# A fused perceiver layer on one core: VectorE's work in the drain thinned or handed to ScalarE, and the drain's lists rewritten

## The chip, the cores and the metric

One of the eight cores of a Trainium2 chip runs the whole program; the others are idle. The metric is the device time of one execution in microseconds (us). Five engines work side by side and synchronize by semaphores: TensorE (PE) multiplies, VectorE (DVE) and ScalarE (ACT) read and write PSUM and SBUF, GpSimd (POOL) does small SBUF work and issues the indexed DMAs, and SyncE (SP) issues the other DMAs. Each engine executes its own list strictly in the order in which it stands in the program, so an instruction that waits holds up everything behind it on that engine.

## The reference: what is computed

The input `x` has 32 batches of 64 rows of 128 numbers, the context 32 batches of 128 rows. Three blocks follow each other, each added to `x`:

```
x = x + cross_attention(layernorm(x), context)           # 16 heads of 64, logits clipped to +-11, softmax, Wo, bo
x = x + attention_block(layernorm(x))                     # inside: LN, phi = elu(x proj)+1, causal linear attention,
                                                          # num / (den + 1e-6), wo; then LN, gelu(h w1 + b1) w2 + b2
x = x + ffn(layernorm(x))                                 # 8 experts, argmax of x gate_w + gate_b + expert_bias;
                                                          # y = relu(x w1[e] + b1[e]) w2[e] + b2[e]
```

All of it is fp32.

## The kernel before, in words

**Pairs and stages.** The 32 batches are taken as 16 pairs (`NG`) of 128 rows, and a pair goes through five stages that run at the same time on different pairs: `xf` (cross attention up to scores and values), `xb` (its heads and output projection), `sc` (features, scores and values of the linear attention), `lb` (its heads and output projection) and `f` (the feed-forward with gelu, then the last layernorm and the gate's logits). `LAGS` says how many steps each stage is behind. `steps` emits the first steps, a loop over middle steps, and the last ones. After step 15 the pairs 11 to 15 (`p11` to `p15`) are still in flight. What is left of them is **the drain**: on each engine a list written out by hand, one call per piece of work. It ends with the routing of the last rows and gives way to the expert tiles.

**PSUM.** There are eight banks, `bank0` to `bank7`. A *chunk* such as `(LB, ("heads", 0), p12)` is one use of a bank: PE fills it (semaphore `bank_filled`), and DVE or ACT drains it (`bank_drained`). In the drain the dictionary `drain` says which bank each chunk takes and in which order; PE may not fill a bank before its last user has drained it.

**The drain's pieces, by pair.** On PE: `l_scores`, `l_av` (fills the four `heads` chunks), `turn` (transposes the divided heads), `out_projection`, then `f_inputs`, `f_up`, `f_down`, `r_inputs`, `r_gate`. `keep_busy(n, ...)` puts n products of the identity in a bank nobody reads, ahead of a piece that waits. On DVE: `divide_heads` (lines 1333, 1334 and 1337: the denominators plus 1e-6, the reciprocals, one product of four heads by their reciprocals), `l_mask` (1324), `l_phi` (1310), `l_finish` (1354, then the row statistics 1343, 1345, 1228), `l_normalise` and `r_normalise` (1234), `affine_out` (1297, `f_t` from the transposed rows), `f_finish` (1382, 1384, statistics), `r_turned` (1395), `r_logits` (1399). On ACT: `l_exp` (1047, 1051), `l_values` (1005), `l_turned` (1034), `f_gelu` (1057). On POOL: `split` (1782, 1784), the `rstd` powers (1759), `add_b2` (1798) and `scatter` (1840), which writes the finished rows of a pair to the places of their experts in the DRAM tensor `slots`.

**Routing.** Experts are chosen in three batches of pairs (`BATCHES`: 0 to 10, 11 to 14, and 15). `route_choose(n)` (1420 to 1425) finds the expert of each row on DVE, `rank(n)` (740, 741) counts on PE, `route_slots(n)` (1438 to 1456) gives each row its slot, and POOL scatters it. `tiles_of_first_batch` computes which expert the first four tiles (`EARLY`) belong to; `tiles_of_rest` (1512 to 1472, with `tile_rows` in it) and `tile_experts` do so for the other 19.

**Expert tiles.** 23 tiles (`MT`) of 128 slots follow. For each, SP loads the rows (`load_slots`, lines 468 and 471), PE transposes them (`e_z`, 919), DVE copies the transposed rows (`e_inputs`, 1699), ACT copies the expert's `w1` (`e_first`, 1176), PE multiplies (`e_up`, 927, into two banks `hA` and `hB`), ACT takes relu of `hA` (1166) and DVE of `hB` (1706), PE multiplies again (`e_down`, 934), DVE adds what is to be added (`e_finish`), and POOL writes the rows out. PE's order is `e_z(n+1)`, `e_up(n)`, `e_down(n-1)`. The row numbers of tiles 4 and later are known only after `tile_rows`, and SP reads them (`rows_known`) only then; it also waits until all scatters have landed (`rest_written`).

## Time and profile before

| what | before |
|---|---|
| median of 3 runs (lowest, highest) | 543.2 us (542.6, 544.26) |
| the profiled execution's own time | 547.75 us |
| its span, first to last instruction | 546.0 us |
| what lies around the span in that execution | 1.75 us |
| mean granted TensorE clock | 0.985 of full |
| busy in the span: PE, DVE, ACT, POOL | 512.2, 396.1, 335.4, 131.0 us |

The times of single instructions below are of the profiled execution, in us from the start of its span. In its rows a product in fp32 counts as two matmuls and a transpose as one. "Idle before" is the time for which the engine had nothing to do just ahead of that row, with what ended it. Since matmuls overlap, a row's own length is more than the distance to the next row's start, and the distance is what a piece costs in a busy list.

### The profile page before, as it was taken

The page shows a single profiled execution, that of the slowest core. Times are in us where ns is not written, and L with a number is a line of the kernel's source. Part 1 is how long each engine was busy: PE and PEld are TensorE (multiplying, and loading weights), DVE is VectorE, ACT ScalarE, POOL GpSimd, SP SyncE. Part 2 cuts the span into 40 slices and gives each one's busy share as a digit, 9 for nine tenths or more (in the row PEclk, how much of TensorE's full clock was granted, in tenths as well). Part 3 has the DMA queues.
Part 4 walks back from the last instruction along what each step waited for, and adds up shares of the span by engine and source line. Part 5 has one row for each costly group of instructions (what it writes and reads, how often), then busy time and mean ns, then how long its engine had stood idle before and what let it go on. Part 6 is the DMA issues. An engine that isn't in the chain of part 4 may idle for free.

```text
span 546.0 us, 17160 instructions
## 1 busy us (share of the span) xinstructions
PE 512.2 (94%) x6040; PEld 453.0 (83%) x6040; DVE 396.1 (73%) x1327; ACT 335.4 (61%) x633; POOL 131.0 (24%) x210
## 2 busy tenths in 40 slices
PE   4698999999999999999999999999999998879995
PEld 4595778897989898989898988889888886768994
DVE  2466756876887778778876887788767887757773
ACT  1356547647974797489648865877587483214662
POOL 5200302212131212121211121121211144342554
PEclk9999999999999999999999999999999998987998
DMA  7933303303030302031103200330000710532430
GB/s 227 315 89 99 98 0 99 98 2 98 2 99 3 98 23 76 0 96 57 40 0 96 88 8 0 96 96 4 1 1 2 204 41 32 176 88 73 106 87 11
DMA packets 39533, 38.63 MB, mean 71 GB/s; under 512 B 2514, under 2 KB 35593, under 8 KB 39480
## 3 DMA queue, kind: packets, MB, share of 16 engines
q1 hardware_dynamic: 37760, 34.60, 22.3%
q0 software_dynamic: 1632, 3.30, 2.2%
q8 instruction: 33, 0.54, 0.4%
q14 instruction: 20, 0.16, 0.1%
q10 hardware_dynamic: 88, 0.03, 0.0%
HBM read 15.81 MB, written 22.56 MB: 70 GB/s over the span
## 4 chain that ended last, share of the span: by engine, by line
PE 82%; DVE 7%; issue 4%; ACT 2%; POOL 2%; DMA 2%; SPq 0%; POOLq 0%; DVEq 0%
PE bank L576 14%; PE bank L578 12%; PE bank L577 11%; PE bank L645 9%; PE bank L627 7%; PE bank L636 5%; PE bank L927 4%; PE bank L934 3%; PE bank L699 3%; PE bank L683 3%; PE bank L717 2%; PE bank L570 2%; PE bank L710 2%; DMA qk_t<-in_L_xattn_Wkv_dram 2%; PE bank L499 1%
## 5 line engine op out<-in xcount | busy, mean ns | idle before, releaser
L1016 ACT ACTIVATE t_hi<-bank 128x512 fp32r<-128x512 f32 x64 | 37.8, 598 | 51.3 <-PE bank L578 50.1
L1303 DVE TENSOR_TENSOR t_lo<-bank,t_hi 128x512 fp32r<-128x512 f32 x64 | 43.2, 689 | 22.3 <-ACT t_hi L1016 21.3
L1310 DVE SCALAR_TENSOR_TENSOR qk_t<-bank,l_parts 128x512 f32<-128x512 f32 x64 | 43.5, 687 | 21.1 <-ACT l_parts L1051 20.5
L1319 DVE TENSOR_SCALAR clipped<-bank 128x512 f32<-128x512 f32 x64 | 43.8, 684 | 16.3 <-PE bank L578 16.0
L1005 ACT ACTIVATE x_parts<-bank 128x512 f32<-128x512 f32 x64 | 37.3, 594 | 25.4 <-PE bank L578 25.4
L1047 ACT ACTIVATE l_parts<-bank 128x512 f32<-128x512 f32 x64 | 38.1, 596 | 17.8 <-PE bank L578 16.5
L627 PE MATMUL bank<-x_parts 128*64 128x65 f32 x1024 | 43.7, 227 | 3.1 <-DVE o_x L1337 2.5
L627 PEld LDWEIGHTS bank<-x_parts 128*64 128x64 f32 x1024 | 35.0, 137 | 12.1 <-DVE o_x L1337 3.8
L576 PE MATMUL bank<-lat_hi,absorbed_lo 128*128 128x256 f32 x128 | 40.6, 317 | 3.0 <-POOL lat_lo L1784 2.0
L1051 ACT ACTIVATE l_parts<-l_parts 128x512 f32<-128x512 f32 x64 | 40.4, 631 | 2.0
L1041 ACT ACTIVATE x_parts<-clipped 128x512 f32<-128x512 f32 x64 | 39.4, 626 | 3.5 <-DVE clipped L1319 3.4
L1759 POOL TENSOR_TENSOR rstd_r<-var_r,minus_half 128x1 f32<-128x1 f32 x16 | 9.0, 562 | 128.2 <-DVE var_r L1228 128.2
L576 PE MATMUL bank<-h_hi,qk_phi_lo 128*128 128x256 f32 x128 | 38.4, 300 | 0.8 <-POOL h_lo L1784 0.8
L577 PE MATMUL bank<-lat_lo,absorbed_hi 128*128 128x256 f32 x128 | 36.9, 288 | 0.0
L578 PE MATMUL bank<-lat_hi,absorbed_hi 128*128 128x256 f32 x128 | 36.9, 288 | 0.0
L577 PE MATMUL bank<-h_lo,qk_phi_hi 128*128 128x256 f32 x128 | 36.1, 282 | 0.0
L578 PE MATMUL bank<-h_hi,qk_phi_hi 128*128 128x256 f32 x128 | 36.1, 282 | 0.0
L1005 ACT ACTIVATE v_l<-bank 128x512 f32<-128x512 f32 x32 | 19.1, 598 | 23.3 <-PE bank L578 23.2
L645 PE MATMUL bank<-wo_l,ot_l 128*128 128x128 f32 x256 | 31.4, 276 | 0.0
L645 PE MATMUL bank<-wo_x,ot_x 128*128 128x128 f32 x256 | 31.2, 275 | 0.0
L576 PEld LDWEIGHTS bank<-lat_hi,absorbed_lo 128*128 128x128 f32 x128 | 25.2, 197 | 6.4 <-issue 2.7
L576 PE MATMUL bank<-wv_hi,ctx_lo 128*128 128x512 f32 x64 | 29.1, 455 | 1.2 <-DVE clipped L1319 0.6
(227 smaller groups left out, 1446.9 us busy)
## 6 DMA issues: line engine op xcount, KB each, us to landing
slots_dram<-empty_record SPq DMA_DIRECT2D x16, 1156.5 KB, 6.6
ctx_in<-in_ctx_dram SPq DMA_DIRECT2D x16, 128.0 KB, 2.2
qk_t<-in_L_ffn_w_dram SPq DMA_DIRECT2D x1, 2048.0 KB, 10.6
l_parts<-slots_dram SPq DMA_DIRECT2D x23, 64.5 KB
o_l<-slots_dram SPq DMA_DIRECT2D x23, 64.0 KB, 1.9
records<-in_x_dram SPq DMA_DIRECT2D x1, 896.0 KB, 8.8
qk_t<-in_L_xattn_Wq_dram SPq DMA_DIRECT2D x1, 512.0 KB, 6.9
qk_t<-in_L_xattn_Wkv_dram SPq DMA_DIRECT2D x1, 512.0 KB, 8.8
```

Source lines behind the costliest of these rows:

```text
L576: mm(bank, left_lo, right_hi, start=True, stop=False)
L577: mm(bank, left_hi, right_lo, start=False, stop=False)
L578: return mm(bank, left_hi, right_hi, start=False, stop=True)
L627: last = mm(bank[b * NL:(b + 1) * NL, m * (DH + 1):(m + 1) * (DH + 1)], probs[:, b, h * NL:(h + 1) * NL], v_x[:, b, h, :], start=True, sto ...
L645: last = mm(bank[:, 0:D], ot[:, c * P:(c + 1) * P], wo[:, c, :], start=(c == 0), stop=(c == 7))
L1005: nc.scalar.activation(dst, src(bank), ACT.Copy).then_inc(drained, 1)
L1041: nc.scalar.activation(probs[:, b, c * 512:(c + 1) * 512], clipped[:, n % 2, :], ACT.Exp, scale=SCALE).then_inc(probs_ready, 1)
L1047: nc.scalar.activation(neg_relu[:, k % 2, :], bank[:], ACT.Relu, scale=-1.0).then_inc(relu_ready, 1)
L1051: nc.scalar.activation(phi_exp[:, k % 2, :], neg_relu[:, k % 2, :], ACT.Exp, scale=-1.0).then_inc(phi_exp_ready, 1)
L1303: V.tensor_tensor(t_lo[:, 2 * k:2 * k + 2, :], bank[:].rearrange("p (m t) -> p m t", m=2), t_hi[:, 2 * k:2 * k + 2, :].bitcast(F32), ALU.s ...
L1310: V.scalar_tensor_tensor(out=qk_t[:, 2 * k:2 * k + 2, :].rearrange("p a b -> p (a b)"), in0=bank[:], scalar=0.0, in1=phi_exp[:, k % 2, :], ...
L1319: V.tensor_scalar(clipped[:, n % 2, :], bank[:], -CLIP / SCALE, CLIP / SCALE, ALU.max, ALU.min).then_inc(drained, 1)
```

## The change

Work is dropped from DVE: the sum of `x` and `b2` is made by POOL (`add_state`), which then adds `zf` (`add_z`), so `f_finish` needs one addition in place of two; the normalised rows are written once and not twice for pairs outside the loop; the expert bias is added once, at the start, to the gate's bias. Work goes from DVE to ACT in the drain: the product by the reciprocals for ten of the 16 groups of four linear-attention heads (`l_divide`, four ACTIVATEs of 64 columns each: all four groups of `p12`, two each of `p13`, `p14` and `p15`), `f_t` for `p11`, `p13`, `p14` and `p15` (`f_turned`), the copy of the transposed rows for `p11` and `p13` (`r_turned`), and relu of `hB` of the expert tiles 0 and 1 (`ALL_RELU`). The six other products by reciprocals stay on DVE, which also keeps all reciprocals (`l_divisors`). The lists of all engines and the bank dictionary are written anew, and `keep_busy` stands in more places, mostly behind the last output projection. The list's core pieces (of the bank dictionary one line stands for all eight; the rest of PE's, DVE's, ACT's and POOL's lists is left out):

```diff
--- before.py
+++ after.py
...
+DIVIDED = (0, 2, 1, 3)
+L_STEPS = 2 * len(DIVIDED) + 2
...
+ALL_RELU = ((0, 0), (0, 1))
...
-        0: [(XB, ("heads", 0), p15), (XB, ("heads", 1), p15), (LF, ("v", 0), p13), (LB, ("T", 0), p12),
...
+        0: [(LB, ("heads", 3), p12), (LF, ("A", 0), p13), (LF, ("qk", 0), p14), (LB, ("heads", 1), p13),
...
+            x_pv(p15, 0)
+            x_pv(p15, 1)
             f_inputs(p11)
...
-            keep_busy(1, LF, ("qk", 0), p14)
             l_qk(p14, 0)
...
+            out_projection(p15, LB, ot_l, wo_l)
             r_inputs(p13)
+            keep_busy(2, F, "gate", p13)
+            r_gate(p13)
             f_down(p14)
-            out_projection(p15, LB, ot_l, wo_l)
-            r_gate(p13)
-            keep_busy(5, F, "zr", p14)
+            keep_busy(1, F, "h", p15)
+            f_inputs(p15)
+            keep_busy(2, F, "w1", p15)
+            f_up(p15)
+            keep_busy(1, F, "zr", p14)
             r_inputs(p14)
-            f_inputs(p15)
+            keep_busy(1, F, "gate", p14)
             r_gate(p14)
-            f_up(p15)
+            f_down(p15)
+            keep_busy(1, R, ("rank", 1), 0)
             rank(1)
-            f_down(p15)
             keep_busy(11, F, "zr", p15)
             r_inputs(p15)
+            keep_busy(1, F, "gate", p15)
             r_gate(p15)
-            keep_busy(4, R, ("rank", 2), 0)
+            keep_busy(5, R, ("rank", 2), 0)
             rank(2)
...
+            def l_divide(g, q):
+
+                bank, drained = filled(LB, ("heads", q), g)
+                act.wait_ge(l_step, g.n * L_STEPS + 2 * DIVIDED.index(q) + 2)
+                for m in range(4):
+                    r = 4 * (g.n - FIRST_DIVIDED) + q
+                    last = nc.scalar.activation(o_l[:, (4 * q + m) * DH:(4 * q + m + 1) * DH],
+                                                bank[:, m * (DH + 1):m * (DH + 1) + DH], ACT.Copy,
+                                                scale=rden_drain[:, r, m:m + 1])
+                last.then_inc(drained, 1)
+
+            def f_turned(g):
+                bank, drained = filled(F, "h", g)
+                nc.scalar.activation(f_t[:], bank[:, 0:P], ACT.Identity, scale=cols[:, 6:7],
+                                     bias=cols[:, 7:8]).then_inc(drained, 1)
+
+            def r_turned(g):
+                copy_out(F, "zr", g, zr_t[:], lambda bank: bank[:, 0:P])
...
             steps(act, even, odd)
 
+            f_turned(p11)
+            x_turned(p15, 0)
+            l_divide(p12, 0)
+            l_divide(p12, 2)
             x_turned(p15, 1)
-            x_turned(p15, 0)
+            l_divide(p12, 1)
+            l_divide(p12, 3)
...
-                bank, drained = filled(E, ("hA", r), i)
-                for c in range(2):
-                    last = nc.scalar.activation(hid_t[:, r % 2, c, :], bank[:, c * P:(c + 1) * P], ACT.Relu,
-                                                bias=gate_b1_t[:, bass.ds(expert * 4 + (NE + c), 1)])
-                last.then_inc(drained, 1)
+
+                for n, name in enumerate(("hA", "hB") if (i, r) in ALL_RELU else ("hA",)):
+                    bank, drained = filled(E, (name, r), i)
+                    for m in range(2):
+                        c = 2 * n + m
+                        last = nc.scalar.activation(hid_t[:, r % 2, c, :], bank[:, m * P:(m + 1) * P], ACT.Relu,
+                                                    bias=gate_b1_t[:, bass.ds(expert * 4 + (NE + c), 1)])
+                    last.then_inc(drained, 1)
...
+            def l_divisors(g, q):
+                bank, _ = filled(LB, ("heads", q), g)
+                d = den_l[:, q // 2, :]
+                heads = bank[:, 0:4 * (DH + 1)].rearrange("p (h e) -> p h e", e=DH + 1)
+                of_l.land(g.n, V.tensor_scalar(d, heads[:, :, DH], 1e-6, None, ALU.add))
+                of_l.land(g.n, V.reciprocal(rden_drain[:, 4 * (g.n - FIRST_DIVIDED) + q, :], d))
...
             def f_finish(g):
 
                 bank, drained = filled(F, "w2", g)
-                dve.wait_ge(b2_added, g.n + 1)
-                V.tensor_tensor(f_sum[:], bank[:, 0:D], zf_b2[:], ALU.add).then_inc(drained, 1)
+                dve.wait_ge(z_added, g.n + 1)
+                V.tensor_tensor(records[:, g.n, D:2 * D], bank[:, 0:D], x_plus_z[:], ALU.add).then_inc(drained, 1)
                 taken(F, "w2", g)
-                of_f.land(g.n, V.tensor_tensor(records[:, g.n, D:2 * D], state[:, g.n, :], f_sum[:], ALU.add))
                 row_stats(g, records[:, g.n, D:2 * D], st_r, mv_r, of_f)
                 var_once(var_r[:], mv_r[:, 1:2]).then_inc(var_r_ready, 1)
 
             def r_normalise(g):
                 dve.wait_ge(rstd_r_ready, g.n + 1)
-                normalise(records[:, g.n, 0:D], records[:, g.n, D:2 * D], mv_r, rstd_r[:, 0:1])
-                normalise(z_r[:], records[:, g.n, D:2 * D], mv_r, rstd_r[:, 0:1]).then_inc(z_r_ready, 1)
+                last = normalise(records[:, g.n, 0:D], records[:, g.n, D:2 * D], mv_r, rstd_r[:, 0:1])
+                if looped(g):
+                    last = normalise(z_r[:], records[:, g.n, D:2 * D], mv_r, rstd_r[:, 0:1])
+                last.then_inc(z_r_ready, 1)
...
-                now(V.tensor_tensor(lg, lg, expert_bias_row[:].unsqueeze(1).to_broadcast(shape), ALU.add))
...
             r_logits(p14)
             route_choose(1)
+            f_finish(p15)
             route_slots(1)
-            f_finish(p15)
             r_normalise(p15)
...
             expert = experts(dve)
             e_inputs(0, 0)
+            e_inputs(0, 1)
             tiles_of_rest()
-            for n in range(MT):
-                if n + 1 < MT:
+            e_inputs(0, 2)
+            tile_rows(EARLY, MT, moved_by[0:1, 0:1])
+            e_finish(0, 0, expert(0))
+            e_inputs(0, 3)
+            tile_experts(EARLY, MT)
+            for n in range(len(ALL_RELU), MT):
+                if EARLY <= n + 1 < MT:
                     e_inputs(*divmod(n + 1, RING))
                 e_relu(*divmod(n, RING), expert(n))
-                if n > 0:
-                    e_finish(*divmod(n - 1, RING), expert(n - 1))
-                else:
-                    tile_experts(EARLY, MT)
+                e_finish(*divmod(n - 1, RING), expert(n - 1))
...
+            def add_state(g):
+                taken(XB, "out", g)
+                if not g.is_first:
+                    pool.wait_ge(z_added, g.n)
+                G.tensor_tensor(x_plus_b2[:], state[:, g.n, :], b2_row[:], ALU.add).then_inc(b2_added, 1)
+
+            def add_z(g):
                 taken(LB, "out", g)
                 if not g.is_first:
                     taken(F, "w2", g.previous())
-                G.tensor_tensor(zf_b2[:], zf[:], b2_row[:], ALU.add).then_inc(b2_added, 1)
+                pool.wait_ge(b2_added, g.n + 1)
+                G.tensor_tensor(x_plus_z[:], zf[:], x_plus_b2[:], ALU.add).then_inc(z_added, 1)
...
+            scatter((1, 9))
...
+            scatter((11, 16))
```

What the rewritten lists amount to shows best in two places.

**DVE, from the choice of experts of pairs 11 to 14 to the copy of the last transposed rows.** `f_sum` and `st_r` belong to `f_finish(p15)`, `base` and `slot_of` to `route_slots(1)`. Before, from the end of `route_slots(1)`:

```order
797 L1455 TENSOR_REDUCE best<-work 128x4
798 L1456 CAST slot_of<-best 128x4
799 L1382 TENSOR_TENSOR f_sum<-bank,zf_b 128x128
800 L1384 TENSOR_TENSOR records<-records,f_sum 128x128
801 L1343 BN_STATS st_r<-records 128x6
802 L1345 BN_AGGR mv_r<-st_r 128x2
803 L1228 TENSOR_SCALAR var_r<-mv_r 128x1
804 L1234 TENSOR_SCALAR records<-records,mv_r,rstd_r 128x128
805 L1234 TENSOR_SCALAR z_r<-records,mv_r,rstd_r 128x128
806 L1395 COPY zr_t<-bank 128x128
```

With the change, from the end of `route_choose(1)`:

```order
754 L1497 TENSOR_TENSOR chosen<-expert_m,best 128x32
755 L1454 TENSOR_TENSOR records<-bank,x_plus_z 128x128
756 L1413 BN_STATS st_r<-records 128x6
757 L1415 BN_AGGR mv_r<-st_r 128x2
758 L1283 TENSOR_SCALAR var_r<-mv_r 128x1
...
769 L1527 TENSOR_REDUCE best<-work 128x4
770 L1528 CAST slot_of<-best 128x4
771 L1289 TENSOR_SCALAR records<-records,mv_r,rstd_r 128x128
772 L1468 COPY zr_t<-bank 128x128
```

`f_finish(p15)` now stands ahead of `route_slots(1)`, and all twelve instructions of `route_slots(1)` stand between its variance and the normalisation; one addition and one normalisation are gone.

**DVE, at the start of the expert tiles.** `ot_l` is written by `e_inputs`, `row_of` by `tile_rows`. Before:

```order
819 L1456 CAST slot_of<-best 128x1
820 L1699 COPY ot_l<-bank 128x128
821 L1512 TENSOR_TENSOR work<-base,thresholds 128x128
...
831 L1472 TENSOR_SCALAR row_of<-rows_skipped 1x19
832 L1699 COPY ot_l<-bank 128x128
```

With the change:

```order
784 L1528 CAST slot_of<-best 128x1
785 L1770 COPY ot_l<-bank 128x128 x2
786 L1584 TENSOR_TENSOR work<-base,thresholds 128x128
...
790 L1562 TENSOR_TENSOR work<-upto_expert,tiles_of 128x64
791 L1770 COPY ot_l<-bank 128x128
...
797 L1544 TENSOR_SCALAR row_of<-rows_skipped 1x19
```

The second tile's copy moves from behind the row numbers to ahead of them, and the third's into their middle.

## Rows read from the trace of the kernel before

**Rows 1.** Windows: busy of PE, PEld, DVE, ACT, POOL; PEclk, DMA share, GB/s.

```profile
80.00:421.50 341.50, 340.84 (x4329) 300.00 (x4328) 263.94 (x832) 245.01 (x447) 67.46 (x113) 1.00 0.17 47
421.50:473.90 52.40, 47.05 (x772) 41.70 (x771) 42.86 (x169) 27.71 (x54) 16.75 (x22) 0.97 0.39 115
473.90:490.20 16.30, 13.32 (x91) 12.02 (x89) 9.84 (x49) 2.18 (x6) 7.05 (x9) 0.90 0.27 75
490.20:500.30 10.10, 8.33 (x45) 7.73 (x46) 7.04 (x35) 3.03 (x8) 1.61 (x3) 0.66 0.23 62
```

**Rows 2.** Windows, same columns: three stretches at the lower granted clock.

```profile
454.35:457.60 3.25, 3.25 (x46) 2.91 (x41) 1.62 (x4) 0.00 (x0) 2.60 (x3) 0.50 0.11 41
481.80:485.00 3.20, 3.20 (x15) 3.20 (x16) 2.01 (x11) 0.80 (x2) 0.94 (x1) 0.50 0.25 62
491.90:498.30 6.40, 5.60 (x26) 5.23 (x26) 4.79 (x23) 1.88 (x5) 0.96 (x1) 0.50 0.19 51
```

**Rows 3.** Timeline of PE: start, length, line, operation, idle before in brackets.

```profile
453.65 1.48 PE L683 MATMUL bank<-qk_t 64*64 64x64 f32 x64 [1.93 <-ACT v_l L1005]
...
473.03 1.06 PE L717 MATMUL bank<-w,g_t 128*128 128x128 f32 x8
473.92 1.95 PE L645 MATMUL bank<-wo_l,ot_l 128*128 128x128 f32 x16
...
481.71 2.04 PE L717 MATMUL bank<-w,g_t 128*128 128x128 f32 x8 [0.49 <-ACT g_t L1057]
...
491.71 1.93 PE L927 MATMUL bank<-ot_l,o_x 128*128 128x128 f32 x8 [0.35 <-DVE ot_l L1699]
...
494.65 2.05 PE L927 MATMUL bank<-ot_l,o_x 128*128 128x128 f32 x8 [0.80 <-DVE ot_l L1699]
```

**Rows 4.** Timeline of ACT: one of 512 columns, four of 128.

```profile
439.13 0.60 ACT L1047 ACTIVATE l_parts<-bank 128x512 f32<-128x512 f32 x1 [1.77 <-PE bank L578]
...
451.94 1.14 ACT L1057 ACTIVATE g_t<-bank,rows_t 128x128 f32<-128x128 f32 x4
```

**Rows 5.** Groups of ACT, 421 to 494 us: busy us, mean ns of one.

```profile
L1057 ACT ACTIVATE g_t<-bank,rows_t 128x128 f32<-128x128 f32 x20 | 5.7, 368 | 13.5 <-PE bank L710 13.5
```

**Rows 6.** Timeline of DVE, drain up to the last row statistics.

```profile
440.12 0.42 DVE L1337 TENSOR_TENSOR o_l<-bank,rden_l 128x256 f32<-128x256 f32 x1
...
447.54 0.28 DVE L1496 SCALAR_TENSOR_TENSOR work<-base,thresholds 128x128 f32<-128x128 f32 x1
...
451.68 1.29 DVE L1310 SCALAR_TENSOR_TENSOR qk_t<-bank,l_parts 128x512 f32<-128x512 f32 x2
...
481.25 0.17 DVE L1438 TENSOR_TENSOR work<-bank,base 128x8 f32<-128x8 f32 x1 [0.72 <-PE bank L741]
...
483.04 0.17 DVE L1456 CAST slot_of<-best 128x4 uint32<-128x4 f32 x1
...
484.12 0.29 DVE L1384 TENSOR_TENSOR records<-records,f_sum 128x128 f32<-128x128 f32 x1
...
485.36 0.18 DVE L1345 BATCH_NORM_AGGREGATE mv_r<-st_r 128x2 f32<-128x6 f32 x1 [0.51 <-DVE st_r L1343]
```

**Rows 7.** Timeline of DVE, last normalisation to the row numbers.

```profile
486.43 0.35 DVE L1234 TENSOR_SCALAR records<-records,mv_r,rstd_r 128x128 f32<-128x128 f32 x1 [0.69 <-POOL rstd_r L1759]
486.69 0.34 DVE L1234 TENSOR_SCALAR z_r<-records,mv_r,rstd_r 128x128 f32<-128x128 f32 x1
...
488.49 0.17 DVE L1420 TENSOR_TENSOR logits<-logits,expert_bias_row 128x8 f32<-128x8 f32 x1
...
494.15 0.16 DVE L1472 TENSOR_SCALAR row_of<-rows_skipped 1x19 int32<-1x19 f32 x1
```

**Rows 8.** Timeline of POOL, one of 16 scatters.

```profile
457.92 0.96 POOL L1840 DMA_INDIRECT slots_dram<-records,slot_of  x1 [0.30 <-issue]
```

**Rows 9.** Timeline of SP, the load of tile 4.

```profile
495.34 0.34 SPq L468 DMA_DIRECT2D o_l<-slots_dram  x1
```

**Rows 10.** The page, DMA issues: KB each, us from issue to landing.

```profile
o_l<-slots_dram SPq DMA_DIRECT2D x23, 64.0 KB, 1.9
```

More of the change, by code:

```diff
@@ new lines, in perceiver_layer @@
+        1: [(XB, ("heads", 3), p15), (XB, ("T", 1), p15), (LB, ("T", 0), p12), (LB, ("heads", 2), p13),
+            (F, "w2", p11), (F, "w2", p12), (LF, ("A", 1), p15), (F, "w1", p13), (F, "h", p14),
+            (R, ("rank", 1), 0), (F, "zr", p15)],
+        2: [(XB, ("heads", 0), p15), (LB, ("heads", 0), p12), (LF, ("v", 0), p13), (LF, ("A", 1), p13),
+            (LB, ("heads", 0), p13), (LB, "out", p13), (F, "zr", p11), (LB, ("heads", 1), p14),
+            (LB, ("heads", 3), p15), (LB, "out", p15)],
@@ new lines, in perceiver_layer @@
+        3: [(F, "h", p11), (LB, ("heads", 2), p12), (LB, ("T", 1), p12), (LF, ("qk", 3), p14),
+            (LF, ("v", 1), p14), (LB, ("heads", 2), p14), (LF, ("v", 1), p15), (F, "w2", p13),
+            (F, "w1", p14), (F, "gate", p13), (F, "gate", p14)],
+        4: [(XB, ("T", 0), p15), (LF, ("v", 1), p13), (LB, "out", p12), (LF, ("qk", 1), p14),
+            (LF, ("qk", 4), p14), (LB, ("T", 1), p13), (LB, ("T", 0), p13), (LB, ("heads", 3), p14),
+            (LB, ("T", 0), p15)],
+        5: [(XB, "out", p15), (F, "h", p12), (LF, ("qk", 7), p14), (LF, ("A", 0), p14), (F, "gate", p11),
+            (LB, ("T", 1), p14), (F, "zr", p12), (F, "h", p15), (R, ("rank", 2), 0)],
@@ new lines, in perceiver_layer @@
+        6: [(XB, ("heads", 1), p15), (LB, ("heads", 1), p12), (F, "w1", p11), (LB, ("heads", 3), p13),
+            (LF, ("qk", 6), p14), (LF, ("A", 1), p14), (LF, ("v", 0), p15), (LF, ("A", 0), p15),
+            (LB, ("heads", 1), p15), (LB, ("T", 1), p15), (F, "w2", p15)],
+        7: [(XB, ("heads", 2), p15), (R, ("rank", 0), 0), (LF, "h", p14), (LF, ("qk", 2), p14),
+            (LF, ("qk", 5), p14), (F, "w1", p12), (LB, ("T", 0), p14), (LB, "out", p14),
+            (LB, ("heads", 2), p15), (F, "zr", p13), (F, "w2", p14), (F, "zr", p14), (F, "gate", p15)],
@@ L880, in _ @@
             l_av(p14, 1)
+            r_gate(p11)
             l_values(p15, 0)
+            f_inputs(p13)
             l_values(p15, 1)
             turn(p14, LB, o_l, 0)
-            f_inputs(p13)
             turn(p14, LB, o_l, 1)
```

220 lines of the change are left out of this document (111 added, 109 removed).

## The prediction

> **What bounds the kernel now.** I read the windows first. From 80 to 421.5 us PE is busy for 340.84 of 341.5 us at a granted clock of 1.00 [rows 1]: the loop is PE's, and work taken from DVE or ACT there buys nothing. From 421.5, where the drain begins, PE is busy for 47.05 of 52.4 us, then 13.32 of 16.3, then 8.33 of 10.1, and the granted clock falls to 0.97, 0.90 and 0.66 [rows 1]. Everything that can be won lies in these 78.8 us. The second view is the clock: three stretches at 0.50, which is 1.2 GHz, of 3.25, 3.20 and 6.40 us [rows 2], each right behind idle time of PE: 1.93 us ahead of the scores, 0.80 us ahead of the second tile [rows 3]. The third is the timeline of PE: the last output projection starts at 473.92 [rows 3]. From there a chain with one pair in it runs through DVE, POOL, ACT and PE, until the row numbers of tile 4 are known at 494.31 and SP issues its load at 495.34 [rows 6, 7, 9]; behind it the expert tiles keep PE full.
>
> **The change part by part.** The loop: POOL gets one more 128-column addition per pair, DVE one fewer (0.33 us from its start to the next instruction [rows 6]). POOL is busy for 67.46 of 341.5 us [rows 1] and PE waits for neither, so I take 0, with 0.3 us either way. `add_state` waits for the previous pair's `add_z`, long done; behind it in POOL's even step stands `add_bo`, for which DVE's `x_finish` would wait about 0.1 us. Without PE's cover that would be 0.1 on every second step, under 1 us in all.
>
> Term A, up to the last output projection. PE's work ahead of it: 47.05 us busy, less 1.6 (3.25 us at half the clock cost half of that [rows 2]), less `f_down(p14)` and `r_inputs(p13)`, which now stand behind it (0.9 from 473.03 to 473.92 [rows 3], and 0.1), less 0.7 for identity products (one where there were four, each a quarter of that `f_down`): 43.75 us. To this come the waits of the new order. I followed each engine's list from 421.5 on with the durations of its rows, each bank's next user behind its last reader. The largest wait is at `l_scores(p14)`: DVE still has `tiles_of_first_batch` ahead of its last two `l_phi`, 4.1 us from 447.54 to 451.68 and 1.3 us behind [rows 6], so PE, which comes there earlier, waits 1.4 us. Next comes `l_values(p14, 1)`, 0.7: it takes bank 3 from `l_qk(p14, 3)`, and DVE reaches that piece's `l_phi` only behind `f_finish(p11)` and two sets of reciprocals. The others are 0.6 at the first `l_qk` (POOL's split of `h`, without the identity product there was), 0.55 at `l_values(p15, 1)` (bank 3 again, DVE's division of `p14`), 0.5 at `turn(p15, 0)` (ACT divides two groups in a row behind `f_gelu(p13)`), 0.35 at `l_av(p14)` (masks), and four of 0.1 to 0.2; together 4.65 us against 5.35 now. DVE loses ten products of 0.42 us [rows 6] and the rest, about 9 of 43 us, and so rarely is last. 43.75 + 4.65 = 48.4, which is 4.0 less than 52.4. The wait at the scores is of the kind that a low stretch followed before; as the pieces behind it partly wait anyway, I charge half of its 1.6. A = -3.2 us, between -1.5 (two such stretches, PE work in full) and -5 (waits half as long).
>
> ACT's division is not in the trace: four ACTIVATEs of 64 columns from PSUM with a scale per row. The nearest row has four of 128 columns in 1.14 us [rows 4]. Half of it, 0.57, is the floor, if only columns counted; the ceiling is four of 512 columns, 2.4 [rows 4]. 64 is nearest to 128, and going from 512 columns to 128 takes 0.60 only to 0.37 [rows 4, 5], so I take 1.0. Ten of them and six smaller copies are 12 us more on ACT, which is busy for 27.71 of 52.4 us [rows 1], so they fit. A division on ACT is 0.6 longer than on DVE, and what waits behind it on ACT is the copy (`l_turned`) that the same pair's projection needs.
>
> The Trainium skill ("ScalarE: Activation LUTs", Rules for kernel authors) speaks against the move: it wants multiplications on VectorE and budgets about 0.3 us an ACTIVATE plus 0.83 ns an element. By that figure, an estimate, a division is 1.4 us, and the gain would be 2.4 us less.
>
> Term B, from the last output projection to the end of `rank(2)`, 16.3 us now. `f_down(p15)` ran at the low clock, 2.04 us against 1.06 [rows 3]: -0.95. One addition less: -0.33; the normalisation once: -0.26 [rows 6, 7]; the expert bias: -0.2 [rows 7]; line 1345 waited 0.51 where 0.15 is usual: -0.35 [rows 6]. Against it, `f_finish(p15)` stands behind `route_choose(1)`, +0.4, and `route_slots(1)`, 1.96 us from 481.25 to 483.21 [rows 6], now stands between it and a normalisation that waited 0.7 for POOL [rows 7]: +1.25. B = -0.45, between -1.4 and +0.5 (low clock again).
>
> Term C, from there to the transpose of tile 4, 10.1 us now. `rank(2)` has a bank of its own, the copies of tiles 0 and 1 follow `slot_of` at once, and ACT takes all relus of both, so PE can start tile 0 1.3 us behind `rank(2)` and goes on without the 0.80 [rows 3]; at full clock it would ask for tile 4 after five groups of four products at 0.9, at 6.0. But the row numbers come 4.1 us behind `rank(2)` now [rows 7] and 0.45 later with two copies more ahead of them, then 1.0 to the DMA and 1.9 to its landing [rows 9, 10]: 7.5. The last scatter gives the same: POOL takes 1.3 us apiece for pairs 11 to 14 [rows 8], then pair 15. So PE waits for SP's load, C = -2.5 at full clock, and about 0 if the low stretch of 6.40 us comes again. I take -1.5. What is late next is the load itself; close behind, `tile_experts` (1.2 us) now stands ahead of DVE's relu of tile 2.
>
> Sum: -3.2 - 0.45 - 1.5 = -5.2 us (rounded). The profiled execution took 547.75 with a span of 546.0: that would be 542.6 and 540.8. Its own time lies 4.55 above the median of the runs, which I take as a shift of that run: 543.2 - 5.2 = **538.0**.
>
> **The rivals.** *The clock holds.* The new identity products cover the gaps; against it, one or two are little for waits of 0.5 us. A -4.0, B -0.45, C -2.5: 7.0, or 536.2, with shorter waits down to 534.
>
> *ACT is dearer.* If the four of a division don't overlap as gelu's do, they take the 0.37 of one each [rows 5], 1.45 to 1.5 together. Six of the ten stand in chains for PE (two of `p12`, one each of `p13` and `p14`, two of `p15`): 6 x 0.45 = 2.7 back, 540.7. For it: a scale is read per row, which no row here shows; against it: gelu's bias is read per row too and they overlap [rows 4]. The Trainium skill's budget ("ScalarE: Activation LUTs", Rules for kernel authors) would come out here.
>
> *POOL's block.* Eight scatters stand ahead of `rstd_z(p13)`, 8 x 1.3 = 10.4 us [rows 8] from 444; DVE's `l_normalise(p13)` at 455.4 just meets it. Two us late makes 540.0.
>
> *Slower: divisions at the price of a full ACTIVATE.* If each costs the 0.60 of 512 columns [rows 4], a division is 2.4 us, 1.4 more than I took, and the six in chains give 8.4: 546.4. It decides from where 5.2 is used up, 0.87 a division, or 0.47 us an ACTIVATE; from 0.53 on it is slower by over 0.3%. Against it: no ACTIVATE of 128 columns comes near that [rows 5].
>
> *It does not do what it says.* The identity products don't hold the clock, every wait is followed by a low stretch, and two more than before, one of 6.40 and one of 3.25 us [rows 2], give back half their length, 4.8: 542.8, no change.
>
> **How the numbers follow.** Forecast 0.52; clock holds 0.20; ACT dearer 0.12; POOL 0.06; no change 0.05; slower 0.05. A difference under 0.3%, 1.6 us, can hardly be told from none. Faster: 0.52 + 0.20 + 0.12 + 0.06 = 0.90, same 0.05, slower 0.05. The range leaves out the last two cases and the far ends of the others: 534.0 to 541.0; the forecast's own is 536.5 to 539.5.
>
> **What would show it.** The loop's PE busy as before; the last output projection near 470.7 on the same scale; ACT's four 64-column instructions in 1.0 us; PE's longest wait at `l_scores(p14)`; PE idle ahead of tile 4's transpose for SP's load; SP's load 5.6 us behind `rank(2)`. I am wrong if the projection starts later than 472.5, if a division passes 1.5 us, or if low stretches sum to more than 12.85 us.

## The result, and the profile after

The kernel after the change takes **538.32 us** (median of 8 runs, 536.71 to 540.47), the kernel before, on the same chip, 543.33 (8 runs, 542.39 to 547.11): a ratio of **0.9914**, 95% interval 0.9887 to 0.9941. The forecast was 538.0. The profiled execution after took 540.47 us with a span of 538.7, which is 7.3 us under the span profiled before; the medians differ by 5.0. Where the other 2.3 went is told below.

The windows after, cut at the same four places as before ([rows 1]; columns as there):

```profile
80.00:418.50 338.50, 337.84 (x4322) 298.81 (x4321) 261.37 (x821) 243.52 (x444) 72.06 (x126) 1.00 0.17 48
418.50:466.50 48.00, 43.59 (x757) 38.80 (x756) 36.34 (x146) 36.13 (x94) 17.08 (x25) 1.00 0.41 128
466.50:485.00 18.50, 15.83 (x109) 14.28 (x109) 8.40 (x43) 4.05 (x12) 8.12 (x12) 0.91 0.23 59
485.00:492.80 7.80, 5.62 (x46) 5.03 (x45) 5.74 (x30) 3.83 (x12) 1.55 (x2) 1.00 0.15 47
```

The reader is to see three things. The first part of the drain is 48.0 us long where it was 52.4, at a granted clock of 1.00. The second is **longer**, 18.5 for 16.3, though DVE has less to do in it. The third is 7.8 for 10.1, at 1.00 where it was 0.66.

PE's timeline after, the rows that answer to [rows 3]: the scores of `p14`, the heads of `p15`, the last output projection, then the end of the second part (L744 is `keep_busy`) and the start of the expert tiles:

```profile
449.47 1.16 PE L695 MATMUL bank<-qk_t 64*64 64x64 f32 x64 [1.25 <-DVE qk_t L1365]
...
464.65 1.06 PE L648 MATMUL bank<-ident,o_l 128*128 128x128 f32 x8 [0.80 <-DVE o_l L1407]
...
466.54 2.02 PE L657 MATMUL bank<-wo_l,ot_l 128*128 128x128 f32 x16
...
476.08 0.39 PE L754 MATMUL bank<-chosen,ones 128*128 128x32 f32 x2
478.16 4.09 PE L744 MATMUL bank<-ident 128*128 128x128 f32 x22 [1.70 <-DVEq L1525]
482.05 0.42 PE L582 MATMUL bank<-ident,records 128*128 128x128 f32 x1
...
484.80 0.37 PE L754 MATMUL bank<-chosen,ones 128*128 128x8 f32 x2
485.02 0.41 PE L936 MATMUL bank<-ident,o_l 128*128 128x128 f32 x2
486.45 1.13 PE L944 MATMUL bank<-ot_l,o_x 128*128 128x128 f32 x8 [1.01 <-DVE ot_l L1770]
...
492.83 0.33 PE L936 MATMUL bank<-ident,o_l 128*128 128x128 f32 x1 [1.00 <-DMA o_l<-slots_dram]
```

The row at 478.16 is the one to look at. Behind `rank(1)` PE stands idle for 1.70 us, not for data but for a bank: the eleven idle products are written to the bank of `zr(p15)`, bank 1, which `rank(1)` has just filled and which `route_slots(1)` drains at 478.05. Behind the wait the clock falls, and the 22 matmuls take until 482.05. DVE's rows for the same time show that nobody needed them that late:

```profile
477.88 0.17 DVE L1524 TENSOR_TENSOR work<-bank,work 128x24 f32<-128x24 f32 x1
...
478.73 0.34 DVE L1289 TENSOR_SCALAR records<-records,mv_r,rstd_r 128x128 f32<-128x128 f32 x1
482.51 0.29 DVE L1468 COPY zr_t<-bank 128x128 f32<-128x128 f32 x1 [3.44 <-PE bank L582]
```

The normalised row of `p15` lay ready at 479.07; its transpose began at 482.05, 3.0 us later. The windows of the clock show the drain's one low stretch, where there were three [rows 2]:

```profile
476.50:479.50 3.00, 1.34 (x11) 1.34 (x12) 2.13 (x15) 0.00 (x0) 0.55 (x1) 0.96 0.32 84
479.50:482.50 3.00, 3.00 (x16) 3.00 (x15) 0.00 (x0) 0.00 (x0) 2.25 (x3) 0.50 0.47 113
482.50:492.80 10.30, 7.99 (x62) 7.00 (x61) 7.02 (x37) 3.83 (x12) 3.21 (x4) 0.99 0.20 61
```

ACT's timeline has the divisions that no row of before showed [rows 4] (four ACTIVATEs are one division):

```profile
422.40 0.92 ACT L1061 ACTIVATE o_l<-bank,rden_drain 128x64 f32<-128x64 f32 x4
423.68 0.93 ACT L1061 ACTIVATE o_l<-bank,rden_drain 128x64 f32<-128x64 f32 x4 [0.35 <-DVE rden_drain L1401]
424.96 1.77 ACT L1061 ACTIVATE o_l<-bank,rden_drain 128x64 f32<-128x64 f32 x8
```

A division is 0.92 us, two in a row 1.77 here (2.00 at most in the drain); I had taken 1.0.

### The profile page after: what moved, and what is told of

The parts are those of the page before. It is cut to its first block, busy times and chain, and to the rows that moved or that the text cites. A ratio compares the mean times of both kernels' runs of the same rounds, so it can differ in the third digit from the quotient of the medians.

```text
span 538.7 us, 17246 instructions
## 1 busy us (share of the span) xinstructions
PE 505.7 (94%) x6044; PEld 447.9 (83%) x6044; DVE 385.3 (72%) x1284; ACT 346.2 (64%) x683; POOL 136.9 (25%) x226
## 4 chain that ended last, share of the span: by engine, by line
PE 80%; DVE 7%; issue 6%; POOL 2%; DMA 2%; ACT 1%; SPq 0%; POOLq 0%; DVEq 0%
PE bank L588 14%; PE bank L590 12%; PE bank L589 12%; PE bank L657 9%; PE bank L639 7%; PE bank L648 5%; PE bank L711 3%; PE bank L944 3%; PE bank L695 3%; PE bank L951 3%; PE bank L722 2%; PE bank L729 2%; PE bank L582 2%; DMA qk_t<-in_L_xattn_Wkv_dram 2%; PE bank L744 1%
## 5 line engine op out<-in xcount | busy, mean ns | idle before, releaser
L1374 DVE TENSOR_SCALAR clipped<-bank 128x512 f32<-128x512 f32 x64 | 43.8, 685 | 16.3 <-PE bank L590 15.7
L1083 ACT ACTIVATE l_parts<-bank 128x512 f32<-128x512 f32 x64 | 38.1, 596 | 17.0 <-PE bank L590 15.7
L657 PEld LDWEIGHTS bank<-wo_l,ot_l 128*128 128x128 f32 x256 | 29.9, 192 | 0.5 <-issue 0.3
L657 PEld LDWEIGHTS bank<-wo_x,ot_x 128*128 128x128 f32 x256 | 30.1, 192 | 0.2
```

What stands on the lines that cost most here:

```text
L657: last = mm(bank[:, 0:D], ot[:, c * P:(c + 1) * P], wo[:, c, :], start=(c == 0), stop=(c == 7))
L1083: nc.scalar.activation(neg_relu[:, k % 2, :], bank[:], ACT.Relu, scale=-1.0).then_inc(relu_ready, 1)
L1374: V.tensor_scalar(clipped[:, n % 2, :], bank[:], -CLIP / SCALE, CLIP / SCALE, ALU.max, ALU.min).then_inc(drained, 1)
```

## The experiments

The drain repeats better from execution to execution than the whole program does. So besides the whole time, each kernel is told by five marks of its own profile: PE's start of `x_pv(p15, 0)`, of the last output projection, of the last product of `rank(2)`, of the transpose of tile 4, and the end of the span. A, B, C and E are the stretches between them, in us; "start" is DVE's first write of `h_t`, in the program's beginning. Each row of marks is one execution. The two kernels that were profiled twice say how far they can be trusted: A and B differ by at most 0.15 us between the two, C by 0.17 and 0.48. So a difference of a few tenths in C is no finding.

| kernel | median us (runs) | ratio to before, 95% | start | A | B | C | E | A to E |
|---|---|---|---|---|---|---|---|---|
| before | 543.33 (8) | 1 | 83.2 | 52.20 | 16.02 | 10.39 | 45.7 | 124.3 |
| before again | 545.1 (1) | | 80.7 | 52.35 | 16.02 | 10.22 | 45.7 | 124.3 |
| after | 538.32 (8) | 0.9914, 0.9887 to 0.9941 | 81.1 | 47.96 | 18.26 | 8.03 | 45.9 | 120.1 |
| after again | 538.25 (6) | 0.9900, 0.9859 to 0.9940 | 78.6 | 47.93 | 18.41 | 8.51 | 45.9 | 120.7 |
| e1, without the eleven | 537.15 (6) | 0.9879, 0.9838 to 0.9920 | 80.8 | 47.92 | 16.33 | 7.65 | 46.3 | 118.2 |
| e2, eleven on a free bank | 536.37 (6) | 0.9874, 0.9832 to 0.9916 | 78.0 | 47.94 | 15.34 | 8.29 | 45.8 | 117.4 |
| e3, no idle products | 538.41 (8) | 0.9910, 0.9876 to 0.9944 | 77.7 | 47.93 | 16.66 | 8.63 | 46.4 | 119.6 |
| e5, e2 with DVE dividing | 540.0 (11) | 0.9938, 0.9914 to 0.9962 | 79.1 | 50.86 | 15.32 | 8.73 | 45.8 | 120.7 |
| e6, e2 with the old expert start | 538.31 (6) | 0.9889, 0.9848 to 0.9930 | 80.5 | 47.87 | 15.28 | 9.94 | 45.7 | 118.8 |
| e7, before with less work only | 542.33 (12) | 0.9965, 0.9941 to 0.9988 | 81.1 | 51.14 | 14.55 | 10.28 | 45.7 | 121.6 |
| e8, e2 with the slots first | 540.19 (7) | 0.9930, 0.9901 to 0.9958 | 83.4 | 47.92 | 17.08 | 10.05 | 45.9 | 120.9 |
| e9, e2 with the rsqrt first | 537.28 (4) | 0.9878, 0.9845 to 0.9912 | 79.0 | 47.59 | 15.32 | 8.58 | 45.9 | 117.4 |
| e10, e2 with the rows first | 537.11 (4) | 0.9865, 0.9833 to 0.9897 | 80.3 | 47.88 | 15.28 | 8.31 | 45.8 | 117.3 |
| e11, e2 + e9 + e10 | 536.25 (5) | 0.9851, 0.9824 to 0.9877 | 80.4 | 47.57 | 15.29 | 8.50 | 45.9 | 117.2 |

### The start is not the kernel's

Both kernels were profiled once more, unchanged.

> The changed kernel itself, unchanged, beside its variants. Its recorded profile has x_pv(p15, 0) at 418.4 us (before: 421.5), though its TensorE ran at a low clock in the first 40 us. Theory: the start-up of the program varies from execution to execution by 1 to 3 us and the loop is no shorter, so the drain starts here anywhere between 417 and 422 us, and the length of the drain, from x_pv(p15, 0) to the end of the program, is within 1.5 us of the recorded one. Rival: VectorE's fewer instructions shorten the loop; then the drain starts again at 418.5 +- 0.5 us where the start-up's clock is high or low. Ratio to the kernel before 0.991 +- 0.003; about 538.3 us.

> The kernel before, unchanged, profiled once more. Five profiles of the changed kernel and its variants show their first h_t at 77.7 to 81.1 us (before: 83.2), with stretches of TensorE at half rate before it of different length, and from there 337.3 to 337.8 us to the drain's first work (before: 338.3). Theory: the start-up's length is a matter of the execution, not of the kernel: here the first h_t lies between 77.5 and 83 us again, and the way from there to the drain is 338.3 +- 0.3 us, so that 0.5 to 1 us of the difference ahead of the drain is the loop's (one add of VectorE less for each pair). Rival: before's start-up is longer than the changed kernel's whenever it is looked at: 82 us or more. Drain as in the recorded profile: 52.4, 16.3, 10.1 us in its three stretches, each +-1 us by where the clock falls.

The drain started at 416.4 us in the changed kernel, with its start at 78.6: earlier than any figure that I gave, but so did the start, and the two drains came out within 0.6 and 0.0 us of their first profiles. Over all fourteen profiles the start lies between 77.7 and 83.4 us, in no order that goes with the kernel. PE's rows say why. Its first long group of small matmuls, in before and in before again:

```profile
16.18 3.78 PE L509 MATMUL bank<-qk_t 64*128 64x128 f32 x32 [0.87 <-DVE qk_t L1239]
```

```profile
15.65 2.06 PE L509 MATMUL bank<-qk_t 64*128 64x128 f32 x32 [0.88 <-DVE qk_t L1239]
```

The same 32 matmuls take 3.78 or 2.06 us: in the first profile PE was at half rate here, and its matmuls are the slower ones until about 31 us (the window from 0 to 40 gives a clock of 1.00 all the same; I go by the rows). This row is 1.7 of the 2.5 us between the two starts; another 0.5 lay ahead of it, where PE waited for the first load. So of the 7.3 us between the two profiled spans, 2.1 are such a start. From the start to `x_pv(p15, 0)` it is 338.5 and 338.4 us in the two profiles of before, 338.0 in e7, 337.3 to 338.0 in all others. The loop thus gains about 0.5 us by the dropped work (before against e7), where the others scatter by 0.7; in the new lists some 0.25 more is only the mark, as `f_inputs(p11)` stood ahead of `x_pv(p15, 0)` and now stands behind it. Of the 5.2 us that are left between the two profiled spans, 1.1 lies on this way, and 4.2 is the drain's.

### The eleven idle products

e1 leaves the call out, e2 gives it another bank, that of `gate(p15)`:

```diff
-            keep_busy(11, F, "zr", p15)
```

```diff
-            keep_busy(11, F, "zr", p15)
+            keep_busy(11, F, "gate", p15)
```

> The eleven idle products behind rank(1) are left out, all others stay. In the recorded profile they wait 1.70 us for their bank and then run for 4.09 us at half clock, until 482.05 us, while the normalised row of p15 lay ready at 479.07 us. Theory (the idle products delay the last tile): out_projection(p15) to the end of rank(2) takes 15.6 us in place of 18.5, if the clock comes back at once, 17.0 us if a low stretch follows the wait of 2.6 us; the whole 1.5 to 2.9 us less than the changed kernel, ratio 0.986 to 0.989. Rival (the clock was the cause, and the idle products only fill time that is lost anyway): the stretch stays at 18 us or more, and the ratio at 0.991.

> The same eleven idle products, written to the bank of gate(p15), which was drained long before, in place of that of zr(p15), which rank(1) has just filled. Theory (the bank is what makes them late): they start right behind rank(1), run at full clock in 2.7 us and end about 479.2 us, when the row of p15 is ready; no low stretch; out_projection(p15) to the end of rank(2) takes 15.6 us (-2.9), ratio 0.986. Rival (the products themselves are too many wherever they write): they end at 481 us or later and the stretch takes 17.5 us or more, ratio 0.990.

PE's timeline of e1 and of e2 behind `rank(1)`:

```profile
475.85 0.39 PE L754 MATMUL bank<-chosen,ones 128*128 128x32 f32 x2
478.98 0.38 PE L582 MATMUL bank<-ident,records 128*128 128x128 f32 x1 [2.74 <-DVE records L1288]
479.15 0.64 PE L744 MATMUL bank<-ident 128*128 128x128 f32 x2
479.84 0.56 PE L738 MATMUL bank<-rows_t,zr_t 128*128 128x8 f32 x2
480.25 2.42 PE L744 MATMUL bank<-ident 128*128 128x128 f32 x10
```

```profile
472.80 0.39 PE L754 MATMUL bank<-chosen,ones 128*128 128x32 f32 x2
473.02 2.70 PE L744 MATMUL bank<-ident 128*128 128x128 f32 x22
475.93 0.30 PE L582 MATMUL bank<-ident,records 128*128 128x128 f32 x1 [0.21 <-DVE records L1289]
```

In e1 the transpose follows `rank(1)` at 3.1 us instead of 6.0, but behind 2.74 us of idling the clock falls (the next five identity products take 2.42 us), and B is 16.33, or 16.7 to the end of `rank(2)` as the expectation counts, near the upper of its two figures. In e2 the products run at full clock, end 0.2 us ahead of the row, and there is no low stretch in the drain at all. B is 15.34, 2.9 under the changed kernel's, as expected. The theory holds: the bank made them late, not their number. So the change as it stands loses 2.9 us of B at one argument of one call. This rests on the marks: by the whole runs neither e1 nor e2 can be told from the changed kernel (e2 0.9832 to 0.9916, after again 0.9859 to 0.9940).

> All ten groups of idle products of the drain are left out (26 products). If they hold the clock: low stretches of 5 to 10 us in sum behind the waits of the drain's end, out_projection(p15) to the end of rank(2) 17 to 19 us, tile 4's transpose 8 to 10 us behind it, so no better than the kernel without the eleven alone and up to 2.5 us worse; ratio 0.987 to 0.994. Rival (they hold nothing, they only take time): the clock is as in the changed kernel or better, and the time is at or below that of the kernel without the eleven alone, ratio 0.985 to 0.988.

Without any idle product PE gets into one low stretch of 14 us (windows of e3):

```profile
462.90:470.50 7.60, 5.31 (x39) 4.36 (x37) 3.38 (x13) 2.80 (x10) 3.69 (x7) 1.00 0.05 19
470.50:484.50 14.00, 8.62 (x37) 7.79 (x38) 7.84 (x46) 2.69 (x8) 5.43 (x6) 0.51 0.31 87
```

The stretch is longer than the 5 to 10 us that I expected, and C (8.63) lies in the scatter of the others. That most of the stretch falls in time in which DVE and POOL are waited for would explain it, but wasn't tested. In all e3 is 2.2 us longer than e2 by its marks. That is what the 26 products are worth when they are placed well. In the changed kernel they are worth nothing: e3 does without all of them and is not behind it (119.6 against 120.1 and 120.7). A is the same in all, 47.9: it needs none of them, and the single one that stands there does nothing that can be seen.

### The divisions, and the work that was dropped

e5 takes the ten `l_divide` from ACT's list and puts them into DVE's, each behind its `l_divisors` (where DVE's own six divisions then stand too):

```diff
-            l_divide(p12, 0)
-            l_divide(p12, 2)
...
             l_divisors(p12, 0)
+            l_divide(p12, 0)
```

> The kernel with the eleven idle products on the free bank (e2), with all ten divisions of the drain that ScalarE has taken given back to VectorE, each right behind its divisors: 10 x 0.42 = 4.2 us more of VectorE, 9.2 us less of ScalarE. Theory (the lighter VectorE is what makes the drain's first part shorter): the stretch from x_pv(p15, 0) to out_projection(p15) grows from 48.0 to 50 - 51.5 us, the whole by 2 to 3.5 us against e2, ratio 0.992 to 0.994. Rival (it is the new order of the lists, with the divisions hidden on either engine): the stretch stays at 48 +- 0.5 us and the ratio at 0.987.

e7 is the kernel before with the diff's `add_state`, `add_z`, `f_finish`, `r_normalise`, `r_inputs` and the expert bias, and nothing else.

> The kernel before with the dropped work alone, all lists in their old order: f_finish adds once (the state is added to b2 on POOL, one POOL addition more for each pair), the drain normalises each row once, the expert bias is added to the gate's bias once. ScalarE, the idle products and the expert start are as before. Theory: the loop is 0.5 to 1 us shorter, the drain 0.5 to 1.5 us (in its end most of all), together 1 to 2.5 us, ratio 0.995 to 0.998. Rival (in the old order the dropped work lies in VectorE's slack, or POOL's additions stand in the way of its rsqrt steps): no difference, ratio 0.999 to 1.002.

A grows by 2.9 us in e5, B stays, C is 0.4 more, which is scatter. It goes where DVE is waited for: PE's wait at `l_inputs(p14)`, 0.82 in the changed kernel, is now 1.94, and there is a new one of 0.60 at `l_values(p14, 0)`:

```profile
430.64 0.41 PE L582 MATMUL bank<-ident,h_z 128*128 128x128 f32 x2 [1.94 <-DVE h_z L1279]
...
442.16 0.50 PE L588 MATMUL bank<-wv_hi,h_lo 128*128 128x512 f32 x1 [0.60 <-DVE qk_t L1355]
```

e7 takes 1.1 us from A and 1.5 from B. 2.9 for the divisions and 1.1 for the dropped work are 4.0 of the 4.2 by which A has shrunk.

How much of this is DVE's work itself needs a second look. About 0.9 of e7's 1.5 us in B came through the clock: its `f_down(p15)` took 1.13 us where before took 2.04, and its B has a granted clock of 1.00. This is its row:

```profile
477.99 1.13 PE L722 MATMUL bank<-w,g_t 128*128 128x128 f32 x8 [0.72 <-ACT g_t L1063]
```

And e5 against e7 compares the new lists with the old ones, with all divisions on DVE in both and the same work dropped (ACT keeps its smaller copies in e5): A is 50.86 against 51.14, A and B together 66.2 against 65.7. A single stretch misleads here, since `r_inputs(p13)` and `f_down(p14)` stand ahead of the projection in the old lists and behind it in the new. By the sum, the new lists up to `rank(2)` gain nothing before the divisions go to ACT, and 2.4 us against e7 once they have and the idle products have their free bank (e2, 63.3). No run moves the divisions in the old lists, so what the move is worth without the new lists stays open. Whole, e7 gains 2.7 us of drain and 0.5 of loop by its profile, and 0.35% (0.12 to 0.59) by its runs.

### The expert start

> The kernel e2 with the expert start as before the change: hB's relu of the first two tiles on VectorE, tile_rows ahead of e_relu(0), tile_experts behind it. Theory (the expert start is worth 1.5 to 2.5 us): from the last product of rank(2) to the transpose of tile 4, 8.3 us in e2, grows to 10.0 - 10.8 us, ratio 0.990 to 0.992. Rival (the shorter way in the changed kernel comes from the clock alone, which stayed high there): it stays at 8.3 +- 0.5 us as long as the clock is high, ratio 0.987.

C is 9.94 us: 1.65 more than e2, at the lower end of what theory asked. PE now waits for `e_inputs` of tile 1, which DVE reaches only behind `tile_rows` (its copy starts at 485.21), and a low stretch follows (PE's timeline of e6):

```profile
485.63 2.05 PE L944 MATMUL bank<-ot_l,o_x 128*128 128x128 f32 x8 [1.70 <-DVE ot_l L1770]
```

So the new start is worth 1.65 us, part of it as a shorter way and part through the clock; e6 doesn't tell the two apart.

### Three orders

In e8, e9 and e10, in this order:

```diff
+            route_slots(1)
             f_finish(p15)
-            route_slots(1)
```

```diff
+            rstd_of_x1(p15)
             scatter((0, 1))
-            rstd_of_x1(p15)
```

```diff
+            tile_rows(EARLY, MT, moved_by[0:1, 0:1])
             e_inputs(0, 2)
-            tile_rows(EARLY, MT, moved_by[0:1, 0:1])
```

> The kernel e2 with VectorE's route_slots(1) back ahead of f_finish(p15). In e2 f_finish(p15) fills the time in which rank(1) runs, and from the last product of rank(1) to that of rank(2) it is 5.79 us. Theory (the new order of these two is worth having, as the prediction said: f_finish first costs route_slots 0.4 us, but the other way about route_slots stands 1.25 us ahead of the row of p15): 6.8 +- 0.3 us here, about 1 us more than e2, ratio 0.989. Rival: POOL's scatters or the wait for the row's rsqrt hide it: 5.8 +- 0.2 us, ratio 0.987.

> The kernel e2 with POOL's scatter((0, 1)) behind rstd_of_x1(p15), as before the change. Now the scatter holds POOL for 1.1 us while VectorE waits for the rsqrt, and TensorE then waits 0.8 us for the row of l_inputs(p14). Theory (that wait is on the path): the stretch from x_pv(p15, 0) to out_projection(p15) is 47.1 to 47.5 us in place of 47.94, ratio 0.9855 to 0.987. Rival (the later waits of the drain, for the attention of p14 on VectorE above all, take it back): 47.8 us or more, no difference.

> The kernel e2 with VectorE's tile_rows(EARLY, MT) ahead of e_inputs(0, 2). In e2 the transpose of tile 4 waits 1.22 us for SyncE's load, which waits for row_of; the copy of e_inputs(0, 2) with its wait stands 0.5 us ahead of it. Theory (row_of sets when tile 4 starts): from the last product of rank(2) to the transpose of tile 4 7.8 to 8.0 us in place of 8.29; the whole 0.3 to 0.5 us less. Rival (tile 2's up product then starts late and TensorE is late for tile 4 itself): 8.3 us or more with a wait of less than 0.8 us at tile 4's transpose.

**e8** costs 3.5 us, more than theory said. From the last product of `rank(1)` to that of `rank(2)` it is 7.55 us, 1.76 more than in e2, since PE waits 1.79 us behind the eleven products for the row of `p15`; and behind that wait the clock falls again, at 485.2 (PE's timeline, a window, and what SP waited for last; columns as in [rows 1] and below):

```profile
483.44 0.30 PE L582 MATMUL bank<-ident,records 128*128 128x128 f32 x1 [1.79 <-DVE records L1289]
485.20:491.00 5.80, 5.04 (x25) 4.59 (x24) 3.10 (x19) 1.32 (x5) 3.19 (x4) 0.52 0.27 92
SPq L479 <- DVE row_of L1544: 1.3, 1, 1.3
```

C is 10.05, 1.76 more than in e2. 0.55 of this goes through the clock: at half clock PE is late with tile 2's transpose, DVE waits 1.26 us for it in the middle of `tile_rows`, and SP issues the load of tile 4 6.85 us behind the last product of `rank(2)` in place of 6.30. The other 1.2 lie between that issue and the transpose (3.2 us, against 2.0 in e2 and 2.4 and 2.9 in the two profiles of the changed kernel), and no run explains them.

**e9** lies between theory and rival: A is 47.59, 0.35 less. The wait at `l_inputs(p14)` is gone, and 0.4 of its 0.8 us comes back at the next piece, because POOL's scatter now stands ahead of the split of `h_t`:

```profile
426.83 0.71 POOL L1833 TENSOR_TENSOR rstd_x<-var_x,minus_half 128x2 f32<-128x2 f32 x1 [9.90 <-DVE var_x L1286]
427.79 1.11 POOL L1923 DMA_INDIRECT slots_dram<-records,slot_of  x1 [0.25 <-issue]
429.90 0.39 POOL L1856 CAST h_hi<-h_t 128x256 fp32r<-128x256 f32 x1 [1.00 <-DVE h_t L1352]
```

**e10** changes nothing, and neither side of its expectation was right. C is 8.31 for 8.29, and tile 4's transpose waits 1.25 us for 1.22. In e10 `row_of` is written at 485.67 and SP's load is issued 1.8 us later, at 487.49; in e2 the two are 1.45 apart. SP's load has two conditions, the row numbers and the landed scatters, and the waits of SP name the one that came last (e2; what is waited for, us in total, times, longest):

```profile
SPq L497 <- DMA slots_dram<-records,slot_of: 6.6, 1, 6.6
```

In e2 and e10 the load waits for the landing of the last scatter. POOL's rows of e2: five scatters in a row behind `route_slots(1)`, 1.27 us apart:

```profile
476.35 1.04 POOL L1923 DMA_INDIRECT slots_dram<-records,slot_of  x1 [2.06 <-DVE records L1289]
477.70 0.96 POOL L1923 DMA_INDIRECT slots_dram<-records,slot_of  x1 [0.30 <-issue]
...
480.23 0.96 POOL L1923 DMA_INDIRECT slots_dram<-records,slot_of  x1 [0.30 <-DVE slot_of L1528]
481.50 0.96 POOL L1923 DMA_INDIRECT slots_dram<-records,slot_of  x1 [0.30 <-issue]
```

From the start of the last one to SP's load it is 3.4 us in e2 (481.50 to 484.89) and in e10 (484.05 to 487.49), 3.5 in the changed kernel (486.94 to 490.42). In the changed kernel POOL had time to spare ahead of the last scatter, because B was late, and the two conditions come together: its load is issued 0.78 us behind `row_of`, as in e8 (0.77), where the row numbers are what SP waits for. In e2, which brings the row of `p15` 2.9 us earlier, the fifth scatter starts as soon as POOL is through with the fourth, and the load is issued 0.7 us later behind `rank(2)` than in the changed kernel. Whether that costs anything can't be read: C is 8.29, between the changed kernel's 8.03 and 8.51. A version that spreads these scatters wasn't tried.

### The best of them

> e2 with both last edits: idle products on the free bank, rstd_of_x1(p15) ahead of scatter((0, 1)), tile_rows ahead of e_inputs(0, 2). By the theories of e2, e9 and e10 the drain and the expert start are 117.5 - 0.6 - 0.35 = 116.5 us (120.2 in the changed kernel): about 3.5 us less than the changed kernel, ratio to the kernel before 0.985 +- 0.002, 535.3 us. If the rivals of e9 and e10 hold, it equals e2, 0.987.

It is the fastest of all here: 536.25 us, ratio 0.9851 (0.9824 to 0.9877), where the change itself has 0.9914 (0.9887 to 0.9941). By the profile its drain is 2.9 us shorter than the changed kernel's, all but 0.2 of which e2's one bank gives; 116.5 was expected and 117.2 came, as e9 gave half and e10 nothing. Its advantage over e2 can't be told from none.

## Why the prediction was right, and where it was wrong

**The time** fell as forecast, to 538.3 against 538.0, in the range. Two of the steps behind it were off by more than a microsecond and one of them in its sign: by the windows the three terms sum to -4.5, for -5.2 forecast, with the loop's gain and the scatter of the medians on top. That the time came out is partly luck.

**The loop.** Taken as 0 with 0.3 either way: it was about -0.5. PE is busy for 337.84 of 338.5 us after as for 340.84 of 341.5 before; where in it the 0.5 lies, no run here shows.

**Term A: -4.4 measured by the windows** (-4.2 by the marks), -3.2 taken, -4.0 with the clock held. The work was priced right: 43.59 us of PE for 43.75, 4.4 us of idling for 4.65. The waits that I named were there at `l_scores(p14)` (1.25 for 1.4), at the first `l_qk` (0.31 for 0.6), at `l_av(p14)` (0.63 for 0.35), at `l_values(p15, 1)` (0.26 for 0.55) and at `turn(p15, 0)` (0.80 for 0.5, but on DVE's half of the divisions, not on ACT's). The second largest that I named, 0.7 at `l_values(p14, 1)`, didn't come, and one came that I had missed: 0.82 at `l_inputs(p14)`, for POOL's scatter ahead of the rsqrt. The 0.8 charged for a low stretch was not to be paid: none of the waits of this part, 1.25 us at most, was followed by one.

**ACT's division: 0.92 us**, taken as 1.0 between 0.57 and 2.4, so the 128-column row was the right neighbour. The rivals in which ACT is dearer fall with it, and e5 shows on which side the division belongs: on DVE it costs 2.9 us of drain in these lists. DVE is what PE waits for, and ACT is busy for 36.13 of 48.0 us even with them. The Trainium skill ("ScalarE: Activation LUTs", Rules for kernel authors) sends multiplications to VectorE as the faster engine, and by its budget, an estimate, a division would be 1.4 us. A single division is indeed faster on VectorE in this case's trace, 0.42 us [rows 6] against 0.92; the kernel as a whole is not, since 2.9 us are lost where VectorE takes them back. With the budget the trace disagrees: 0.92 us for one and 1.77 for two.

**Term B: +2.2 measured, -0.45 taken.** This is the step that failed, and as far as the runs show not through its entries. e2, which differs from the changed kernel in one bank only, takes 15.7 us from projection to the end of `rank(2)`, and the step's sum was 15.85. The two pieces that moved behind the projection, counted as 1.0 us out of A, were entered in B at nothing, and no reason was given. It was right all the same: `f_inputs(p15)` starts 4.5 us behind the projection in the changed kernel and 4.4 in before. What is missing in the sum is the bank of the eleven idle products. I had followed each bank's next user behind its last reader for A, and in B had read idle products as filling for waits, which can't themselves wait. They did, for 1.70 us, and then ran at half clock past the time when their cover was needed. My case for a clock that falls had a low stretch as something that follows a wait of the chain, not of the padding. (The order of `f_finish(p15)` and `route_slots(1)`, charged there at +0.4 and +1.25 against before, is not refuted by e8, which finds it 1.8 us better than the other way about: in the new lists `rank(1)` comes behind `f_down(p15)`, in the old ahead of it.)

**Term C: -2.3 measured**, -1.5 taken, -2.5 with the clock held; it held. PE waited for SP's load as forecast (1.00 us), and SP's load came 5.3 us behind the end of `rank(2)` for 5.6. I had said that the last scatter gives the same as the row numbers, and in the changed kernel it does (0.78 us from the one, 3.5 from the other); only with the free bank does the scatter alone bind, as e10 shows.

**The clock.** I gave "the clock holds" 0.20. A and C held it, B lost it behind a wait that the change itself made. One row I read wrongly: the stretch of 6.40 us does not begin behind the 0.80 ahead of the second tile (494.65) but at about 491.9, behind waits of 0.63 us and less, and the 0.80 lies inside it. POOL's block of eight scatters ended at 451.36, in time for `l_normalise(p13)` at 453.57: no wait, as the forecast had it.

**The profiled execution** before was taken as 4.55 us slow "in itself". Its start, 83.2 us where all others but e8 (83.4) have 77.7 to 81.1, accounts for 2 us or more of that.

## What to carry to other kernels

An idle product is an instruction like any other: it waits for its bank, and everything behind it waits along. Give padding a bank whose last reader is long done, put no more of it than the wait it stands in, and look in the trace at whether the data it waits for was ready before it ended. When a VectorE list is what TensorE waits for, thinning it pays (here ten divisions of 0.42 us came off it, and 2.9 of the 4.2 us were won), while a shift in order buys only as far as the next engine's queue, here POOL's scatters. And where runs scatter by 1%, compare stretches between marks of the profile, and profile one kernel twice to learn what each stretch can tell: A and B repeated to 0.15 us when the medians could not tell 2 us, C only to 0.5.
